# A bidirectional state-space layer and a box filter on one core: the 64 tiles of an image written out in all five programs

## What was changed

`unrolled` takes the place of `phases` for all five engines: the loop over the images stays, and the 64 tiles of an image are written one after the other. The condition that says in which tiles a 2 x 128 x 128 piece of the image is turned is put in terms of the tile's number (1 to 28).

```diff
-                self.turns = 1 <= at <= 2
+                self.turns = 1 <= at <= 2 * LOOP
                 self.turned = self.turns or at == 2 * LOOP + 1
+
+        def unrolled(eng, start, body, flush):
+            with eng.Fori(0, B) as b:
+                start(b, b * PER_IMAGE)
+                for i in range(PER_IMAGE):
+                    body(b, Tile(b, i, i, i // 2))
+                flush(b, b * PER_IMAGE + PER_IMAGE)
+                yield b
...
-            for b in phases(sp, start, body, flush):
+            for b in unrolled(sp, start, body, flush):
...
-            for b in phases(pe, start, body, flush):
+            for b in unrolled(pe, start, body, flush):
...
-            for b in phases(act, start, body, flush):
+            for b in unrolled(act, start, body, flush):
...
-            for b in phases(dve, start, body, flush):
+            for b in unrolled(dve, start, body, flush):
...
-            for b in phases(pool, start, body, lambda b, end: None):
+            for b in unrolled(pool, start, body, lambda b, end: None):
```

## What the kernel has to compute

```python
def selective_scan(u, delta, A, Bm, Cm, D):
    def step(h, inp):
        u_t, d_t, B_t, C_t = inp
        dA = jnp.exp(d_t[..., None] * A)
        h = dA * h + (d_t * u_t)[..., None] * B_t[:, None, :]
        y = jnp.einsum('bdn,bn->bd', h, C_t)
        return (h, y)
    ...
    return jnp.transpose(ys, (1, 0, 2)) + u * D

def mamba(seq, p):
    ...
    x = silu(causal_conv(x, conv_w, conv_b))
    ...
    delta = jax.nn.softplus(jnp.einsum('blr,dr->bld', dt, dt_w) + dt_b)
    y = selective_scan(x, delta, A, Bm, Cm, Dp)
    y = y * silu(z)
    return jnp.einsum('bld,cd->blc', y, out_w)
```

## Where the time went without the edit

| | |
|---|---|
| time, median of 3 (lowest to highest) | 30,877.99 us (30,868.01 to 30,928.25) |
| profiled execution: its own time, its span | 30,719.47 us, 30,717.8 us |
| instructions in the trace | 1,385,445 |
| instruction queue q8 | 5,385 packets, 88.23 MB, 1.3% of the DMA engines' span |
| PE busy (weight loads beside it) | 26,059.6 us, 85% (14,515.8 us, 47%) |
| DVE busy | 25,452.3 us, 83% |
| POOL busy | 22,962.0 us, 75% |
| ACT busy | 16,799.3 us, 55% |
| chain that ended last, by engine | PE 47%, issue 18%, DVE 16%, SPq 6%, ACT 6%, DMA 3%, POOL 2% |
| mean granted clock of PE | 0.796 |

### Its profile

The page is one execution under the profiler, slowest core; times in us unless marked ns, Lnnn a source line. Parts: engine busy times, 40 slices in busy tenths (PEclk is TensorE's granted clock), DMA queues, the critical chain, the costliest instruction groups (busy, mean ns, idle before and its releaser), DMA issues.

```text
span 30717.8 us, 1385445 instructions
## 1 busy us (share of the span) xinstructions
PE 26059.6 (85%) x615700; PEld 14515.8 (47%) x615700; DVE 25452.3 (83%) x14889; ACT 16799.3 (55%) x25555; POOL 22962.0 (75%) x9284
## 2 busy tenths in 40 slices
PE   7888878888888878888788887888978888788897
PEld 4445444444444444444444454444544454444454
DVE  7888778887788887888778888788887888778887
ACT  5555455554555545555455554555545555455554
POOL 6777767787677876778767877678867787677886
PEclk8887778887778877878778877788877888777887
DMA  3333433334333343443433334343343333433434
GB/s 78 88 87 86 88 83 88 88 88 91 82 87 88 87 92 82 91 89 86 87 86 88 88 88 85 87 92 88 86 88 88 87 89 88 84 88 86 89 88 85
DMA packets 1631138, 2677.22 MB, mean 87 GB/s; under 512 B 516736, under 2 KB 911504, under 8 KB 1485200
## 3 DMA queue, kind: packets, MB, share of 16 engines
q1 hardware_dynamic: 1625488, 2586.82, 38.4%
HBM read 1343.26 MB, written 167.77 MB: 49 GB/s over the span
## 4 chain that ended last, share of the span: by engine, by line
PE 47%; issue 18%; DVE 16%; SPq 6%; ACT 6%; DMA 3%; POOL 2%; DVEq 0%; ACTq 0%; POOLq 0%
PE pb L474 21%; PE py L487 10%; DVE big L852 8%; PE pre L436 6%; SPq L311 5%; DVE Bm L891 3%; PE py L495 2%; ACT big L656 2%; POOL big L1058 2%; PE pt L440 2%; PE pt L445 2%; DMA delta<-delta 2%; PE pre L428 2%; DVE delta L881 2%; PE pc L452 1%
## 5 line engine op out<-in xcount | busy, mean ns | idle before, releaser
L1058 POOL TENSOR_TENSOR big<-big,Cb 128x1024 f32<-128x1024 f32 x8192 | 21007.4, 2588 | 6154.6 <-DMA Cb<-c_scratch 3762.5
L852 DVE TENSOR_TENSOR_SCAN big<-big,pb 128x1024 f32<-128x1024 f32 x8192 | 18525.4, 2275 | 3561.6 <-PE pb L474 3498.2
L474 PE MATMUL pb<-Bm,duT 32*32 32x128 f32 x524288 | 11489.7, 312 | 2771.9 <-DVE big L852 1599.7
L656 ACT ACTIVATE big<-delta,A_s 128x508 f32<-128x508 f32 x16384 | 10534.2, 706 | 4676.3 <-DMA delta<-delta 4632.4
L474 PEld LDWEIGHTS pb<-Bm,duT 32*32 32x32 f32 x524288 | 8825.8, 118 | 7774.7 <-issue 7722.5
L487 PE MATMUL py<-big,sum_s 128*32 128x256 f32 x65536 | 5408.4, 457 | 169.4 <-POOL big L1058 148.4
L487 PEld LDWEIGHTS py<-big,sum_s 128*32 128x32 f32 x65536 | 1934.5, 124 | 3447.1 <-issue 2551.3
L428 PE MATMUL pre<-xw,conv_w 128*128 128x512 f32 x4096 | 2356.2, 658 | 108.1 <-DMA xw<-in_x_dram 92.8
L891 DVE TENSOR_TENSOR Bm<-pt,sum_s 128x2048 f32<-128x2048 f32 x1024 | 2315.9, 2262 | 84.5 <-PE pt L445 84.5
L689 ACT ACTIVATE tmp<-pre,chan_s 128x512 f32<-128x512 f32 x1024 | 701.9, 685 | 2450.8 <-PE pre L436 2450.6
L436 PE MATMUL pre<-u,dt_w 128*128 128x512 f32 x2048 | 1983.1, 1069 | 66.0 <-ACT delta L690 60.3
(11 more groups left out here) (92 smaller groups left out, 14056.7 us busy)
## 6 DMA issues: line engine op xcount, KB each, us to landing
delta<-delta SPq DMA_DIRECT2D x16384, 64.0 KB, 2.0
Cb<-c_scratch SPq DMA_DIRECT2D x4096, 256.0 KB, 6.8
xw<-in_x_dram SPq DMA_DIRECT2D x512, 128.0 KB, 5.8
acc_scratch<-ostage SPq DMA_DIRECT2D x512, 128.0 KB, 2.5
xw<-xT_scratch SPq DMA_DIRECT2D x512, 128.0 KB, 5.6
big<-acc_scratch SPq DMA_DIRECT2D x32, 2048.0 KB, 26.6
xin<-in_x_dram SPq DMA_DIRECT2D x256, 128.0 KB, 6.7
xT_scratch<-xout SPq DMA_DIRECT2D x256, 128.0 KB, 6.2
```

The lines of the kernel that those rows point to most:

```text
L474: mm = pe.matmul(to[32 * c:32 * c + 32, :, STEP * k:STEP * k + STEP], duT[r:r + 32, d, k, 32 * h:32 * h + 32], Bm[r:r + 32, d, k, 4 * c:4 ...
L656: act.activation(decay[:, d, h, :, nh, 1:L], step, ACT.Exp, scale=A_s[:, o, h, nh:nh + 1]).then_inc(exp_done, 1)
L852: dve.tensor_tensor_scan(hid[:, unit % 8, :], a, pb[:, unit % 2].rearrange("p s t -> p (s t)"), 0.0, ALU.mult, ALU.add).then_inc(scan_done, 1)
L1058: pool.tensor_tensor(v, v, Cb[:, d, :, 2 * sp:2 * sp + 2, :].rearrange("p n s t -> p s n t"), ALU.mult).then_inc(mulc_done, 1)
```

## A guess before measuring

PE, DVE and POOL take turns at being last in a tile of some 55 us, so PE's pauses are mostly paid. A saving of 680 us, taken between 524 and 896, gives 30,200 us, range 29,850 to 30,620.

## Timing with the edit

Run time went down by 2.8%.

| | before | after |
|---|---|---|
| median, same chip (lowest to highest) | 30,903.12 us (30,868.01 to 30,972.08) | 30,024.46 us (30,001.26 to 30,163.62) |
| ratio, 95% interval | | 0.9723 (0.9693 to 0.9753) |

The change is faster by 879 us, 2.8%. The profiled execution of the new kernel took 30,163.62 us, the slowest of its four, and that of the kernel before 30,719.47 us, faster than the others of its kernel; so the two traces stand only 556 us apart, and sums over a trace are to be read beside that. Lines after the change stand 8 further down (L474 is now L482, L852 is L860).

What follows compares the result with a forecast made beforehand.

Steps and rivals of the forecast that it cites:

- The head of an iteration is paid by the whole kernel: Inner loops: an iteration's first product starts 2.49 us after the scan, against 0.15 us inside; most of it on the path.
- The direct term: Heads of inner-loop iterations: 28 removed in each image, 224 in all, at 2.34 us each, 524 us saved.
- The second measure: Spacing of output reads, 55.6 us looped against 53.6 written out: 2.0 us for each of 448 loop tiles, 896 us.
- The branches of the other engines too: Inner loops: the other engines' branches counted among everything a loop costs, inside the 896 us; no size of their own.
- No more is fetched: Instruction queue: 88.23 MB for 1,385,445 instructions, so loops fetch anew every pass and longer programs should move no more.
- The way to the other side: Written-out code stalling 2.4 us more in each of 448 tiles: 1,075 us cost, ending about 31,430 us; chance of slower 0.09.

## Afterwards

### Why the prediction was right in direction and range, and where its sum fell short

The main cause of the outcome: TensorE's program jumped back 208 times, and each jump made the engine wait for its own program. With TensorE's tiles alone written out the kernel took 29,960.9 us against 30,706.98 on the same chip (ratio 0.9759), 2.4% of the 2.8% that the full change brought (ratio 0.9723, beside the kernel before at 30,903.12 us). With the other four engines' tiles alone written out it took 30,753.84 us (1.0012). With 96 jumps in place of 208 it took 30,287.45 us (0.9866).

- **The head of an iteration is paid by the whole kernel: right.** The prediction read that the first product after a jump starts 2.49 us after the scan that frees its bank, where 0.15 us is usual, and held that most of this is on the path. The lateness (how long after both that scan and PE's work before it the first product of a tile starts) went in the sum over the kernel from 632 to 47 us, and VectorE's wait for the products from 3,498 to 2,717 us: 585 us of lateness less, 234 us less of a second pause that followed right behind some jumps, 36 us more of other pauses, 783 us together, beside those 782. With TensorE alone written out the same three are 587 + 234 - 8 = 813 us, of which 746 reached the time of the kernel.
- **The direct term, 224 heads x 2.34 us = 524 us: too small.** Two things were off. The count is 208 jumps and not 224, since the last iteration of a loop falls through; the lateness fell by 2.81 us for each in the mean, so the term is 585 us. And a second pause of 2.25 us behind each of the 104 jumps of the first loop, 234 us, was not in it: the prediction looked at one head, of the second loop, which has none. Moving TensorE's code by 16 instructions, with all jumps kept, took these pauses away, and the kernel was 220 us faster (30,486.48 us, ratio 0.9922).
- **The second measure, 2.0 us for each of 448 loop tiles, 896 us: near the outcome, and for the wrong reason.** It compared 28 loop tiles with four that were written out already (55.6 against 53.6 us) and took the difference for the loop's. After the change those four took 55.4 us and no longer 54.0 (means over all images), while tiles 1 to 28 went from 57.3 to 55.3 and tiles 33 to 60 from 55.7 to 54.8. Before, PE stood at the lower of its two clock levels (1.2 and 2.4 GHz) for 17.8 us of each of the four, against 22.0 and 20.8 us of a tile in the loops; after, 21.6 against 19.2 and 19.7. So the four were no sample of written-out code. In the two traces the 448 loop tiles gained some 650 us and the 32 others of this kind lost some 44, where the measure had 896 and nothing. The mean granted clock of the whole kernel hardly moved, 0.796 to 0.803.
- **"The branches of the other engines too": nothing there.** They took 0.04 to 0.07 us each, and with these engines' tiles alone written out nothing was gained. An iteration has at most 169 instructions on them and some 4,900 on TensorE.
- **No more is fetched: right in the sum, and the reading behind it wrong.** The prediction set the 88.23 MB of one queue against the 1,385,445 instructions of all engines, found 64 bytes each, and took it that every loop is fetched anew in every pass. But that queue brings TensorE's program alone, 1,255,893 instructions or 80.4 MB; the rest was fetched on top of them, and the change took 7.8 MB of it away. The other four engines' queue moved 2.17 MB before and 8.47 after: their loops had not been fetched in every pass, and written out they are. The two queues together moved 90.40 MB before and 88.88 after, and the growth on the second cost nothing that the runs show beyond the 47 us of the kernel with those four alone written out.
- **The way to the other side, worse stalls in straight code: it happened, at 36 us** in place of the 1,075 us of that case. 372 us of such pauses (those over 0.4 us, inside products) remain.

The prediction, 30,200 us, took a gain of 680 us, a little under the middle (710 us) of its two measures, one too small and one for a reason that did not hold; 30,024.46 us is in its range. That 680 came as near to the measured 879 as it did is in part luck. The price of a jump with this kernel, second pauses included, is 3.6 us (746/208, TensorE alone) to 4.2 us (879/208, the full change). That the full change brings more than TensorE alone isn't shown: the intervals of the ratios overlap (0.9693 to 0.9753 and 0.9742 to 0.9775), and the two did not run side by side.

The Trainium skill, Runtime: NRT & Kernel Launch, section Instruction fetch mechanics, states that a sequencer streams its program in blocks of 16 KiB or 256 instructions, and that a taken branch to a target outside the two blocks at hand has to fetch it before execution goes on. For TensorE the trace agrees: packets of 16,384 bytes, pauses on a grid of 256, and 4.3 to 4.5 us for PE's jump over 4,900 instructions. The other four engines' queue moved packets of 8,192 bytes, 128 instructions; their jumps over 76 to 169 instructions took 0.04 to 0.07 us, without a fetch to wait for. The same section calls the cost of passing from block to block mostly hidden; the trace after agrees, for of some 4,900 blocks 124 came with a pause of over 1 us inside a product, yet all such pauses over 0.4 us add up to 372 us, 1.2% of the time. Advanced Engine Details and Errata, section Control Flow Timing, of the Trainium skill gives a compare-and-branch about 108 ns; a branch within reach was faster here, and PE's jump about 40 times as long, so the measured figure is the one to count with for a long body.

### What to carry to other kernels

Before a loop of a program is costed, count the instructions of its body on each engine: with some 4,900, on TensorE here, a jump back took over 4 us in the median, and with 76 to 169, on the other engines, 0.04 to 0.07 us. Lengths between were not tried. Write out the long one only, or put more work in an iteration: 96 jumps in place of 208 gave 56% of what writing TensorE's tiles out gave. Where the loop has to stay, see in the trace whether the engine pauses a second time a few instructions behind the jump: then the target may lie just ahead of a border between two blocks, and a few instructions more ahead of the loop, run once for each pass of the outer loop (16 here), may take that pause away.

### What the runs showed of the hardware

- PE can run out of its program in straight code: pauses of up to 5 us inside a product, those over 1 us all at multiples of 256 instructions from one another, give or take one. A product's 128 instructions take 1.1 us at the full clock, so by an estimate PE uses up a block in about 2.2 us. A packet of its instruction queue took 1.2 us in the median once it had begun, and PE went on 1.44 us in the median after it had landed. What sets when the packet begins, and what passes between landing and going on, the trace doesn't tell.
- TensorE's program and that of the other four engines came through two queues, in packets of 16,384 and of 8,192 bytes. Looped code of the four was for the most part not fetched again: 2.17 MB in loops, 8.47 MB written out.
- A jump back of PE cost packets too: 2.3 for each jump, 477 in all, which the change took away.
- A jump target of PE with 4 instructions ahead of a border between blocks cost a second pause of 2.25 us in each jump; with 244 ahead of it there was none.
- The jump back at the end of an image, to the start of the image's program, took PE a median of 5.7 us in the kernel before and in the one after, 7 times in each.
- The four tiles between the loops were granted more of the full clock before the change; no run was made to find out why.
